# First attention of a fused two-layer kernel: units of work by query tile in place of units by head group

## What was changed

A unit is now a query tile t, a key block kb and two key heads: its 512 columns per key head are the four query heads that share this key head, for one tile. The blocks of a tile come diagonal first, tile 0 first, so a tile's output is complete long before the last unit, and each tile (or batch of tiles: 0 and 1, then 2, then 3) is transposed, divided, normed and projected between later units. In element 0 the stacking, the maxima and the row transfers also go by tile, and the first six units run among the scores for the maxima of later tiles. The exponentials go round ten slots in place of two sets of five. The back's transposition of x3 and its hidden products move from the end of the attention into the up products. In the diff, notes beginning with # name the engine.

```diff
-UNITS = [[(0, h, 0, 0), (3, h, 512, 384), (1, h, 640, 128)] for h in range(H)]
-UNITS.append([(2, h, 256 * h, 256) for h in range(H)])
+TILE_GROUPS = [[j for j, (qt, _, _) in enumerate(MAX_GROUPS) if qt == t] for t in range(NT)]
+UNITS = [(t, kb, pair) for t in range(NT) for kb in [t] + list(range(t)) for pair in range(H // 2)]
+NQ = len(UNITS)
+NU = 10
+STEPS = [(t, kb) for t, kb, pair in UNITS if pair == 0]
+PV_BANKS = (7, 4, 7, 4)
+Z_BATCHES, Z_BANKS = ((0, 1), (2,), (3,)), (4, 7, 4)
+X_BATCHES, X_BANKS, X_COL = ((0, 1, 2), (3,)), (7, 4), (0, 2)
-STACK_FIRST = [("k", 0), ("q", 0), ("k", 1)] + [("q", pair) for pair in range(1, NH // 2)]
+STACK_FIRST = [("k", 0, 0), ("k", 0, 1)] + [("q", t, half) for t in range(NT) for half in range(2)]
+N_HOLD = 60
+PV_AT = (5, 7, 7, 11, 11, 13, 17, 17, 19)
+O_AT = (7, 9, 15)
+Z_AT = (12, 18)
+OUT_TILES_AT = 14
-FILL = (8, 3, 0, 3, 14)
+FILL = (6, 4)
...
# SyncE: the maxima's rows go into the stack by tile in element 0
+                if first(b):
+                    for t in range(NT):
+                        sp.wait_ge(act_mrow, t + 1)
+                        for a in range(PARTS):
+                            sp.dma_start(qstack[ROWS + a:ROWS + a + 1, :, t * P:(t + 1) * P],
+                                         mparts[NH * a:NH * (a + 1), t * P:(t + 1) * P]).then_inc(m_first[t], 16)
...
# GpSimd: only the units of a tile's own key block are masked
+                masks(b, (0, 1, 2, 3, 6, 7))
+                root(b, 0, var_z, root_z, Z_BATCHES, 0)
+                masks(b, (12, 13))
+                root(b, 0, var_x1, root_x1, Z_BATCHES, 0)
+                root(b, 0, var_z, root_z, Z_BATCHES, 1)
...
# ScalarE
             def exps(b, n):
...
-                if n == 0 and first(b):
-                    act.wait_ge(w_lo, 7)
+                if first(b) and n in (4, 7):
+                    act.wait_ge(w_lo, 2 if n == 4 else 4)
+                if n >= NU:
+                    act.wait_ge(pe_av, NS * b + (n - NU) // 2 + 1)
+                pair = unit_pair(b, n)
...
# TensorE: scores for the maxima, one mask matmul per bank
-                for k in range(2 * hn):
-                    dst = ps[:, pair + k // hn, k % hn * n:(k % hn + 1) * n]
-                    mm(dst, qstack[0:ROWS, h0 + k, cols(qt)], kstack[0:ROWS, (h0 + k) % H, 0:n],
-                       start=True, stop=False)
-                    last = mm(dst[:, qt * P:n], ident_h[:], future_h[:, 0, :], start=False, stop=True)
+                for half in range(2):
+                    bank = ps[:, pair + half, 0:hn * n].rearrange("p (h n) -> p h n", h=hn)
+                    mm(bank[:, :, qt * P:n], ident_h[:], future_h[:, 0:hn, :], start=True, stop=False,
+                       skip_group_check=True)
+                    for k in range(hn):
+                        h = h0 + half * hn + k
+                        last = mm(bank[:, k, :], qstack[0:ROWS, h, cols(qt)], kstack[0:ROWS, h % H, 0:n],
+                                  start=False, stop=True, skip_group_check=True)
...
# TensorE: stacking q in element 0, by query tile
+                    for i in range(NH // 2):
+                        for a in range(PARTS):
+                            last = mm(ps[0:TERMS * HD, pair + i // 4, cols(i % 4)], sel_q[:, a, NH // 2 * half + i, :],
+                                      qparts[:, a, cols(t)], start=(a == 0), stop=(a == PARTS - 1))
...
# TensorE: a unit is two matmuls of 512 columns, a step of values four
-                for kb, h, col, q0 in UNITS[u]:
-                    n_q = S - q0
-                    last = mm(ps[:, pair + col // 512, col % 512:col % 512 + n_q], kstack[:, h, cols(kb)],
-                              qstack[:, H * g + h, q0:S], start=True, stop=True)
+                for i in range(2):
+                    h = 2 * heads + i
+                    last = mm(ps[:, pair + i, :].rearrange("p (g q) -> p g q", g=G), kstack[:, h, cols(kb)],
+                              qstack[:, h::H, cols(t)], start=True, stop=True)
...
-                        last = mm(ps[32 * h:32 * h + 32, bank, q0:S], vext[:, kb, h, :],
-                                  probs[:, g % 2, u, col:col + S - q0], start=(kb == 0), stop=(kb == 2))
+                for h in range(H):
+                    last = mm(ps[32 * h:32 * h + 32, PV_BANKS[t], :], vext[:, kb, h, :],
+                              probs[:, slot(2 * n + h // 2), h % 2 * S:(h % 2 + 1) * S],
+                              start=(kb == t), stop=(n == LAST_STEP[t]))
...
# TensorE: element 0, in place of stacked_scores(), after N_HOLD idle matmuls
+            def first_tiles():
+                for n in range(4):
+                    stack_first(n)
+                pe.wait_ge(act_stack, 4)
+                for j in TILE_GROUPS[0]:
+                    scores_for_max(0, j)
...
+                pe.wait_ge(act_stack, 8)
+                for k, j in enumerate(TILE_GROUPS[2]):
+                    scores_for_max(0, j)
+                    if k < 2:
+                        transpose_max(0, k)
+                    if k in (3, 5, 7):
+                        exact_unit(0, (k - 3) // 2)
+                pe.wait_ge(act_stack, 10)
+                for k, j in enumerate(TILE_GROUPS[3]):
+                    scores_for_max(0, j)
+                    if k == 0:
+                        transpose_max(0, 2)
+                    if k in (1, 3, 5):
+                        exact_unit(0, 3 + (k - 1) // 2)
+                    if k == 4:
+                        values(0, 0)
...
# TensorE: the units of an element, its end, and the up products
-                for n in range(NQ):
+                for n in range(FIRST_UNIT[2] if first(b) else 0, NQ):
                     exact_unit(b, n)
...
+                    for step in range(NS - 1):
+                        if PV_AT[step] == n:
+                            values(b, step)
+                    for t in range(NT - 1):
+                        if O_AT[t] == n:
+                            transpose_o(b, t)
...
+                    for k in range(2):
+                        if Z_AT[k] == n:
+                            transpose_z(b, k)
+                    if n == OUT_TILES_AT:
+                        project_out(b, 0)
+                values(b, NS - 1)
+                project_out(b, 1)
                 if back:
                     values1(prev, NB1 - 1)
-                values(b, G - 1, 1)
-                values(b, G - 1, 2)
-                for t in range(NT):
-                    transpose_o(b, t)
+                transpose_o(b, 3)
                 if more:
                     project(b + 1)
                     project_qk(b + 1)
-                keep_clock(FILL[0], 0)
-                transpose_z(b)
-                keep_clock(FILL[1], 0)
-                project_out(b)
-                if back:
-                    transpose_x3(prev)
+                transpose_z(b, 2)
+                transpose_x1(b, 0)
+                project_out(b, 2)
                 if more:
                     project_v(b + 1)
-                if back:
-                    for f in range(3):
-                        hidden1(prev, f)
-                keep_clock(FILL[2 if back else 4], 0)
-                transpose_x1(b)
-                if back:
-                    hidden1(prev, 3)
-                keep_clock(FILL[3], 0)
+                keep_clock(FILL[0], 0)
+                transpose_x1(b, 1)
+                keep_clock(FILL[1], 0)
...
                 for m in range(NM):
                     experts_up(b, m, more, back)
                     if m == 1:
                         gate(b)
-                    if back and 9 <= m < 13:
-                        output1(prev, m - 9)
+                    if back and m == 0:
+                        transpose_x3(prev)
+                    if back and 1 <= m < 1 + NF:
+                        hidden1(prev, m - 1)
+                    if back and SIN_AT + 6 <= m < SIN_AT + 6 + NF:
+                        output1(prev, m - SIN_AT - 6)
...
# VectorE: the three parts of the maxima before the transposition, in small tiles
-                front.link(ve.tensor_copy(mparts[:, 0, :], ps[0:NH, 0, :]))
-                ve.tensor_tensor(mrow[:], ps[0:NH, 0, :], mparts[:, 0, :], ALU.subtract).then_inc(dve_mrow, 1)
...
+                chain.link(ve.tensor_copy(nparts[:, tiles, 0, :], negmax[:, tiles, :]))
+                chain.link(ve.tensor_tensor(nrest[:, tiles, :], negmax[:, tiles, :], nparts[:, tiles, 0, :],
+                                            ALU.subtract))
...
# VectorE: order of an element (tile batches between the second attention of the element before)
                 if has_back:
                     norm_x2(prev)
...
                 uT_out(b, 0)
                 if has_back:
+                    x2T_out(prev)
+                uT_out(b, 1)
+                divide(b, 0)
+                if has_back:
+                    qk_halves1(prev)
+                divide(b, 1)
+                z_stats(b, 0)
```

(165 more changed lines are left out.)

458 lines of the change are left out of this document (228 added, 230 removed).

## What the kernel has to compute

```python
def reference(...):                      # x: (4, 512, 128)
    q = (x @ Wq + bq).reshape(b, n, 4, 4, 8).transpose(0, 2, 3, 1, 4) / 8 ** 0.5
    k, v = ((x @ W + c).reshape(b, n, 4, 8) for W, c in ((Wk, bk), (Wv, bv)))
    a = softmax(where(causal, einsum('bghnd,bmhd->bghnm', q, k), -1e10))
    o = einsum('bghnm,bmhd->bghnd', a, v)      # -> (b, n, 128), ordered (h, g, d)
    x = layernorm(x + (layernorm(o) * ln_g + ln_b) @ Wo + bo)
    cw = top2_softmax(x @ gate_w.T)            # of the first 4 of 8 experts
    h = silu(einsum('td,edh->teh', x, w1)) * einsum('td,edh->teh', x, w3)   # 704 wide
    x = layernorm(x + einsum('te,ted->td', cw, einsum('teh,ehd->ted', h, w2)))
    x = layernorm(x + causal_softmax((x @ Wq1) @ (x @ Wk1).T / 8) @ (x @ Wv1))
    hid = x @ fW1 + fb1                        # 512 wide
    hid = hid + (cos(th) * wr + sin(th) * wi) * wi * sin(th + 0.1 * hid) * 0.1
    return layernorm(x + relu(hid) @ fW2 + fb2)
```

## Where the time went without the edit

| | |
|---|---|
| time, median of 3 runs | 582.83 us (579.27 to 584.98) |
| profiled execution: time, span | 585.64 us, 583.9 us |
| TensorE matmul busy | 512.8 us (88%) |
| VectorE busy | 360.1 us (62%) |
| ScalarE busy | 233.1 us (40%) |
| GpSimd busy | 119.5 us (20%) |
| mean granted TensorE clock | 0.96 |

### Its profile

One profiled execution on the slowest core, in us unless ns is written; L12 is line 12 of the kernel. 1 busy time (PEld: TensorE's weight loads), 2 busy tenths in 40 slices (PEclk: granted clock), 3 DMA queues, 4 the chain that ended last, 5 costly groups with the idle time before them and its releaser, 6 DMA issues.

```text
span 583.9 us, 9599 instructions
## 1 busy us (share of the span) xinstructions
PE 512.8 (88%) x3570; PEld 381.3 (65%) x3585; DVE 360.1 (62%) x827; ACT 233.1 (40%) x352; POOL 119.5 (20%) x282
## 2 busy tenths in 40 slices
PE   4987588999998988998988989999989879999883
PEld 3354135788874556887874557889755568889673
DVE  7378113656894567765885468668865558433655
ACT  3353583343006727631007637440047247320233
POOL 8045361100005422000007421000045310000010
PEclk8597699999999999998999999999999979999999
DMA  4610000330000001410000003200000000000000
GB/s 109 244 52 1 4 2 12 77 65 1 2 5 0 1 13 30 96 33 8 2 5 1 1 12 77 49 19 1 1 5 2 2 0 1 1 19 1 1 0 20
DMA packets 12969, 14.22 MB, mean 24 GB/s; under 512 B 2129, under 2 KB 11848, under 8 KB 12704
## 3 DMA queue, kind: packets, MB, share of 16 engines
q1 hardware_dynamic: 12376, 10.68, 7.3%
q0 software_dynamic: 544, 2.88, 1.4%
HBM read 10.84 MB, written 2.52 MB: 23 GB/s over the span
## 4 chain that ended last, share of the span: by engine, by line
PE 50%; issue 32%; DVE 9%; ACT 4%; POOL 4%; DMA 0%; POOLq 0%; SPq 0%; DVEq 0%; ACTq 0%
PE ps L963 8%; PE ps L895 6%; PE ps L875 4%; PE ps L782 4%; PE ps L784 4%; PE ps L783 4%; PE ps L824 3%; PE ps L841 2%; ACT hidT L620 2%; PE ps L811 2%; PE ps L1020 2%; DVE negmax L1207 1%; POOL hidT L520 1%; PE ps L826 1%; PE ps L980 1%
## 5 line engine op out<-in xcount | busy, mean ns | idle before, releaser
L620 ACT ACTIVATE hidT<-ps 128x1024 f32<-128x1024 f32 x80 | 78.2, 1030 | 150.1 <-PE ps L875 149.3
L1207 DVE TENSOR_REDUCE negmax<-ps 128x2 f32<-128x1024 f32 (+3 forms) x88 | 98.2, 1127 | 29.9 <-PE ps L826 28.8
L963 PE MATMUL ps<-down,hidT 128*128 128x128 f32 x768 | 101.0, 281 | 0.8 <-DVE hidT L1308 0.8
L963 PEld LDWEIGHTS ps<-down,hidT 128*128 128x128 f32 x768 | 91.8, 193 | 5.8 <-DVE hidT L1308 1.3
L527 POOL TENSOR_TENSOR ln_s<-ln_s,power 128x4 f32<-128x4 f32 x20 | 20.3, 1014 | 358.1 <-DVE ln_s L1171 357.9
L1308 DVE TENSOR_TENSOR hidT<-silu,ps 128x512 f32<-128x512 f32 x88 | 59.9, 686 | 39.9 <-PE ps L784 20.9
L646 ACT ACTIVATE silu<-ps 128x512 f32<-128x512 f32 x88 | 52.1, 597 | 61.6 <-PE ps L784 58.2
L782 PE MATMUL ps<-x_hi,up_hi 128*128 128x512 f32 x176 | 71.5, 407 | 1.3 <-DVE x_lo L1263 0.8
L784 PE MATMUL ps<-x_hi,up_lo 128*128 128x512 f32 x176 | 69.4, 394 | 0.0
L783 PE MATMUL ps<-x_lo,up_hi 128*128 128x512 f32 x176 | 69.4, 394 | 0.0
L824 PE MATMUL ps<-kstack,qstack 96*128 96x256 bf16 (+3 forms) x256 | 63.1, 316 | 6.1 <-DVE negmax L1207 3.0
(11 more groups left out here) (190 smaller groups left out, 681.8 us busy)
## 6 DMA issues: line engine op xcount, KB each, us to landing
qstack<-q_scr SPq DMA_DIRECT2D x9, 384.0 KB
hidT<-in_L_ffn_w POOLq DMA_DIRECT2D x2, 1408.0 KB, 10.5
down<-in_L_ffn_w SPq DMA_DIRECT2D x4, 320.0 KB, 3.7
q_scr<-qparts SPq DMA_DIRECT2D x9, 128.0 KB
xin<-in_L_attn_x SPq DMA_DIRECT2D x4, 256.0 KB, 3.6
out<-y SPq DMA_DIRECT2D x4, 256.0 KB, 2.3
kstack<-k_scr SPq DMA_DIRECT2D x27, 32.0 KB
f<-in_L_ffn_W SPq DMA_DIRECT2D x2, 256.0 KB, 4.2
```

The source lines that it names most:

```text
L620: sc.activation(probs[:, g % 2, u, :].rearrange("p (a n) -> p a n", a=2), ps[:, pair:pair + 2, :], ACT.Exp, scale=SCALE0).then_inc(act_exp, 1)
L963: last = mm(ps[:, DOWN_BANKS[t], cols(e)], hidT[:, EXPERT_TILES[e][j], cols(t)], down[:, e * (FULL + 1) + j, :], start=(e == 0 and j == 0) ...
L1207: ve.tensor_reduce(negmax[:, qt, h0:h0 + 2 * hn].rearrange("p (a h) -> p a h", a=2), ps[:, pair:pair + 2, 0:hn * n].rearrange("p a (h n) - ...
```

## Timing with the edit

Slower: a run takes 1.5% more time than it did.

| | before | after |
|---|---|---|
| time, median | 581.57 us (579.27 to 584.98) | 590.38 us (589.10 to 592.92) |
| ratio, 95% interval | | 1.0152 (1.0086 to 1.0218) |
| profiled execution: time, span | 585.64 us, 583.9 us | 589.10 us, 587.4 us |

The change makes the kernel 1.5% slower. Some executions in experiments 3 and 4 are slow, at a lower granted clock; all medians and ratios here are of fast ones.

A forecast was written before the change was run, and what follows sets the result against it. It took element 0's plain sequence of stages and TensorE's wait for one long chain at each attention's end as what counts. Element 0's 13 us plus 9 us from elements 1 to 3 made 22: 583 to 561 us, range 546 to 577.

The forecast's parts named there:

- Element 0, forecast at 13 us less: Element 0: plain sequence of stages; savings in units, transfer and end, less 5 us charged to maxima, give about 13 us.
- The transfer of the maxima: Element 0: the 6.8 us of transfer are hidden for three tiles and partly for the last, about 5 us less.
- the stage of maxima: Element 0: narrower q stacking matmuls, and units and transpositions ahead of scores VectorE awaits, charged 5 us to this stage.
- units and end together, from which 13 us were to come: Element 0: six units among later maxima save about 9 us; only the last tile's chain staying saves 4 us.
- 1.56 us per unit: Element 0: twenty units in 31.2 us, so 1.56 us each; six moved among the maxima save about 9 us.
- Elements 1 to 3, forecast at 3 us less each: Elements 1 to 3: 3 us less per element, 9 us in all, from idle time, fewer fillers and wider unit matmuls.
- the sum for the steady element: Elements 1 to 3: moved work is not free in full units and up products; idle time, fillers, wider matmuls return 3 us.
- The last back, called untouched: The last back, after the elements: the change was said to leave it untouched, with no term in the sum.
- The hidden products, taken as work that the end has to carry: End of attention, elements 1 to 3: hidden products move into up products, not free there as TensorE is full; within 3 us.
- The way to slower, 599 us: Elements 1 to 3: tile chains make each wait 8 us more in units, element 0 gives only 8: 599 us; slower 0.08.

The follow-up runs named there:

- experiments 3: Changed kernel with x3's transposition and hidden products back in the end, its norm earlier, sines, output products and last norm as before: 584.66 us, 1.0062 of before.
- 4: Changed kernel with tile and second-attention steps one unit later, the latter's value products two, in elements 1 to 3 alone: 584.12 us, 1.0054 of before.

## Review

### Why the prediction was wrong

**The main cause.** In elements 1 to 3 the change takes TensorE's work out of the end of the attention, where TensorE waits for a chain anyway, and puts it into units and up products, where it brings waits of its own. From the maxima of element 1 to the up products of element 3 TensorE worked 4.6 us less than before (346.7 to 342.1) and was idle 18.2 us more (29.9 to 48.0): 10.1 more in the units, 5.9 in the maxima, 5.3 in the up products, and only 3.1 less in the ends. So the ends got 22.9 us shorter, but the units 15.4 longer, the up products 14.1, the maxima 6.8 and the tail 3.9. That is 17.3 us lost, against 14.0 us that element 0 gives.

The largest single piece is the place of the back's last norm, which follows the hidden products to a later position and stands before two expert products on VectorE. With sines, output products and last norm three positions earlier, and nothing else changed, the kernel took 582.84 us, 1.0031 of before (0.9997 to 1.0065), where the change alone has 1.0152: some 7 of the 8.8 us by which it is slower. Moving the hidden products in the old kernel, with the same late norm behind them, cost 17.1 us (599.43 against 582.30 us). Fillers among the units of the old kernel, 4.3 us of TensorE work per element, cost 9.6 us, so there is little room in that stage; but TensorE's busy time in the units grew by only 1.8 us per element in the change, and two thirds of the growth of the units is idle time. The sizes don't simply add: putting the hidden products back into the new kernel returned only some 5 us (584.66 us), since the end then was as long as it had ever been (19.1 us, 18.6 before the change).

**Element 0, forecast at 13 us less: the sum came out, in part by luck.** It gave 14.0 us in this pair of traces (139.6 to 125.6 us up to its last up product). The transfer of the maxima, 6.8 us, has no stretch of its own any more (5 us were counted for it), and the stage of maxima got 5.9 us longer (31.9 to 37.8; 5 were charged). But units and end together, from which 13 us were to come, gave 8.5 (26.3 and 17.7 us before, 23.2 and 12.3 after). The prediction read 1.56 us per unit from a window that held 5 us of the end; it was 1.3. Another 3.9 us lie ahead of the first scores, where nothing had been counted: the stacking took 10.7 us at a granted clock of 0.50 before, and 6.7 us at 1.00 after. In another trace with the old kernel's element 0 unchanged the stacking took 8.3 us at 0.66 and the last up product ended at 136.6 us, so 11.0 us is as well supported as 14.0.

**Elements 1 to 3, forecast at 3 us less each: wrong.** They take 2.9, 5.6 and 5.0 us more. The step that failed is the sum for the steady element: it let moved work cost in units and up products what it saves in the end, counted idle time, fillers and wider matmuls as pure gain, and put new waits in the stages that it filled at nothing. Of that gain 1.9 us came in element 2: 0.8 of idle time in the end (3.8 to 3.0) and 1.1 of fillers (3.7 to 2.6); the units' own scores and value products kept their 21.8 us. Against it TensorE was idle 3.5 us more in the units (3.6 to 7.1), 2.2 in the up products (0.1 to 2.3) and 1.8 in the maxima (3.5 to 5.2). Idle time is not a store that a change draws on. It is a wait, and a step that is moved can take its waits along.

Three of these waits can be named:

- In the units TensorE meets steps whose operands VectorE, ScalarE or GpSimd have not finished: 7.1 us idle in element 2, where 3.6 were before. With these steps a unit later the stage fell from 37.7 to 36.2 us with TensorE's busy time unchanged at 30.7 us, so at least 1.5 us are waits that the order makes. How much of the rest another order could give back is not settled.
- In the up products the transposition of x3 waits 1.4 us for its norm, and the hidden products 0.9 us for the low part.
- At the last up products VectorE does the back's last norm before two expert products, and TensorE waits 2.2 us for them. With sines, output products and norm three positions earlier the tail took 60.6 us in place of 64.4, as long as before (60.5). The Trainium skill's page "PSUM — Partial Sum Buffer" (section "Engine vs sequencer instructions") says that VectorE's queue is strictly first in, first out. The trace agrees: the product at 386.49 us starts after the norm's statistics, though its silu was done at 384.89.

**The last back, called untouched.** The tail, in which it runs, grew from 60.5 to 64.4 us behind the late last norm, and with that norm earlier it did not grow.

**The hidden products, taken as work that the end has to carry: mis-sized.** In the old kernel the end took 17.7 us in element 0, which has no back and no hidden products, and 18.6 us in elements 1 and 2, which have them. This was to be read from the trace before: three microseconds of TensorE work lay in the shadow of the chain of norms. Taken out of the end of the old kernel, they saved 0.8 us there and cost 3.9 us in the up products.

**The way to slower, 599 us, was the right kind of mechanism with the wrong size and a chance of 0.08.** It named waits of 8 us in the units of each steady element; the units grew by 4.9 to 5.3 us, of which 3.1 to 3.5 are idle time, and the up products, which it left out, by 3.9 to 5.1.

### What to carry to other kernels

Before work is moved off a critical chain, ask of each stage that receives it what it is full of. Where TensorE was busy 89% of the stage, 4.3 us more work cost 3.2 us, and where it was busy nearly throughout, 3.1 us cost 3.9, while the same work had cost 0.8 us in another chain's shadow. Then ask what the moved step waits for, and what stands behind it on every engine: here the norm that moved along cost some 7 us by itself. A stage that exists both with and without the work (here the end in element 0 and in element 1) tells what the work costs there. Where a program is a prologue and a loop, price the two apart: a change can be right for the one and wrong for the other.

### What the runs showed of the hardware

The granted clock can fall after short waits of TensorE, and need not. Four windows: the last up products of element 1 and the first scores and down products of element 2, in the kernel after, and then the same two in the kernel whose steps among the units stand a unit later, which has the same work and waits there:

```profile
252.00:256.00 4.00, 1.80 (x14) 0.93 (x12) 3.34 (x15) 2.08 (x3) 1.02 (x1) 0.98 0.01 2
256.00:260.00 4.00, 4.00 (x23) 3.37 (x24) 1.23 (x1) 0.00 (x0) 0.00 (x0) 0.59 0.48 133
250.00:254.00 4.00, 1.81 (x15) 0.94 (x13) 3.30 (x15) 2.08 (x3) 1.02 (x1) 1.00 0.01 2
254.00:258.00 4.00, 3.85 (x34) 3.31 (x34) 1.22 (x1) 0.00 (x0) 0.00 (x0) 1.00 0.49 133
```

In the kernel after TensorE was busy 1.80 of 4 us, and in the next 4 us, fully busy, it had 0.59 of its clock, that is, mostly the level of 1.2 GHz. In the other it was busy 1.81 of 4 us and kept the level of 2.4 GHz. So these waits alone do not decide it, and what does is not shown. The stage of maxima shows what waits and clock cost; elements 1, 2 and 3 of the kernel after, then element 2 of the other:

```profile
126.50:162.50 36.00, 33.62 (x295) 30.73 (x295) 29.67 (x41) 1.17 (x3) 0.00 (x0) 1.00 0.01 3
256.00:296.00 40.00, 36.97 (x295) 33.45 (x296) 29.49 (x41) 0.59 (x1) 0.00 (x0) 0.92 0.05 15
389.50:428.50 39.00, 36.71 (x295) 33.16 (x296) 29.49 (x41) 0.59 (x1) 0.00 (x0) 0.92 0.03 9
254.00:292.10 38.10, 34.00 (x295) 30.76 (x296) 29.48 (x41) 0.59 (x1) 0.00 (x0) 1.00 0.06 15
```

The same 295 matmuls took 36.0 us where no wait stood ahead of them, 38.1 us behind the waits at the full clock, and 40.0 and 39.0 us behind them at a mean of 0.92. So the lower clock cost 0.9 to 1.9 us of the 3 to 4 us, and the other 2.1 came at the full clock too, most of them as idle time (4.1 us in place of 2.4). The Trainium skill's page "TensorE: Matmul & The Clock Gate" (section "What's actually happening") says that the throttled state is the default and activity releases it. One trace here agrees, in that the half level follows a stretch that was less than half busy; the other shows that such a stretch need not bring it.
